# Scores, hop sum and elu worked on in PSUM, and low parts of the weights moved from GpSimd to VectorE, in a four-layer graph network

**Trace summary.** One profiled execution on the slowest core, in us unless ns is written; L12 is line 12 of the kernel. 1 busy time (PEld: TensorE's weight loads), 2 busy tenths in 40 slices (PEclk: granted clock), 3 DMA queues, 4 the chain that ended last, 5 costly groups with the idle time before them and its releaser, 6 DMA issues. The chain is left out here.

```text
span 331.9 us, 7150 instructions; the slowest of 8 cores (324.8 to 331.9 us)
## 1 busy us (share of the span) xinstructions
PE 311.3 (94%) x2475; PEld 281.9 (85%) x2475; DVE 251.1 (76%) x719; ACT 170.5 (51%) x566; POOL 118.8 (36%) x134
## 2 busy tenths in 40 slices
PE   8997877799999999999999899899999999999996
PEld 3796767688998889889998799799999798898985
DVE  1579687989998999869998848987776446854663
ACT  2343341445634946239348454657653579217671
POOL 2487561302241721126404312436103247321351
PEclk9589585999999999999999999999999999999999
DMA  6845410010100100000000001100001000110001
GB/s 155 271 88 160 137 34 16 1 42 10 32 32 19 33 18 2 1 32 2 18 0 4 0 6 44 34 2 18 2 0 34 0 3 1 34 34 2 1 2 63
DMA packets 12828, 11.47 MB, mean 35 GB/s; under 512 B 885, under 2 KB 11898, under 8 KB 12794
## 3 DMA queue, kind: packets, MB, share of 16 engines
q1 hardware_dynamic: 12378, 10.76, 10.8%
q10 hardware_dynamic: 416, 0.27, 0.4%
HBM read 8.93 MB, written 2.10 MB: 33 GB/s over the span
## 5 line engine op out<-in xcount | busy, mean ns | idle before, releaser
L356 POOL TENSOR_TENSOR rstd<-veps,expo 128x2 f32<-128x2 f32 x32 | 23.3, 728 | 85.6 <-DVE veps L903 85.3
L646 ACT ACTIVATE area_a<-ps,row_max 128x128 f32<-128x128 f32 x128 | 45.6, 416 | 5.6 <-DVE row_max L1130 5.6
L385 POOL TENSOR_TENSOR area_a<-area_a,inv_exps 128x512 f32<-128x512 f32 x32 | 33.0, 1043 | 22.2 <-DVE inv_exps L1135 22.2
L646 ACT ACTIVATION_READ_ACCUMULATOR area_a<-ps,row_max 128x1 f32 x128 | 32.8, 257 | 0.0
L908 DVE TENSOR_SCALAR hn<-x,mv,rstd 128x256 f32<-128x256 f32 x64 | 30.5, 520 | 2.6 <-POOL rstd L356 2.3
L1555 PE MATMUL ps<-k_hi,h_lo 128*128 128x256 f32 (+1 forms) x96 | 27.4, 332 | 3.5 <-DVE h_lo L912 3.5
L1555 PE MATMUL ps<-k_lo,h_hi 128*128 128x256 f32 (+1 forms) x96 | 29.3, 315 | 1.1 <-DVE edge L970 0.9
L895 DVE BATCH_NORM_STATS2 stats<-x 128x6 f32<-128x256 f32 x64 | 23.8, 413 | 6.7 <-DMA x<-x 6.6
L1555 PE MATMUL ps<-k_hi,h_hi 128*128 128x256 f32 (+1 forms) x96 | 28.4, 305 | 0.0
L1130 DVE TENSOR_REDUCE row_max<-ps 128x4 f32<-128x512 f32 x32 | 21.3, 680 | 8.5 <-PE ps L1555 8.4
L1555 PEld LDWEIGHTS ps<-k_lo,h_hi 128*128 128x128 f32 x96 | 20.6, 215 | 2.7 <-issue 1.4
(11 more groups left out here) (175 smaller groups left out, 965.4 us busy)
## 6 DMA issues: line engine op xcount, KB each, us to landing
x<-x SPq DMA_DIRECT2D x8, 256.0 KB, 2.8
out_x<-x SPq DMA_DIRECT2D x8, 256.0 KB, 2.1
area_a<-l_wqkv SPq DMA_DIRECT2D x3, 512.0 KB, 5.1
adj_ij<-adj SPq DMA_DIRECT2D x8, 128.0 KB, 2.2
adj_ji<-adj_t SPq DMA_DIRECT2D x8, 128.0 KB, 2.2
area_b<-l_wk SPq DMA_DIRECT2D x3, 256.0 KB, 6.4
area_c<-l_w SPq DMA_DIRECT2D x2, 256.0 KB, 5.4
area_c<-l_wout SPq DMA_DIRECT2D x1, 512.0 KB, 4.0
```

The lines of the kernel that those rows point to most:

```text
L356: gp.tensor_tensor(rstd[k][n % 2][:, :], veps[k][n % 2][:, :], expo[:, :], ALU.pow).then_inc(sem[f"rstd{k}"], 1)
L385: gp.tensor_tensor(half(exps, q), half(exps, q), half(inv_exps, q).unsqueeze(2).broadcast_to([P, HALF, N]), ALU.mult)\
L646: e = act.activation(half(exps, q)[:, i, :], bank(f"dots{q}", n)[:, i * N:(i + 1) * N], ACT.Exp, bias=half(row_max, q)[:, i:i + 1], accum_ ...
```

**Starting point.**

| what | value |
| --- | --- |
| time, median of 3 runs | 333.68 us |
| profiled execution, its time | 333.67 us |
| its span (slowest core, core 6) | 331.9 us |
| spans of the eight cores | 324.8 to 331.9 us |
| mean granted clock, core 5 and core 6 | 1.000 and 0.959 |
| TensorE busy (core 6) | 311.3 us, 94% |
| VectorE busy | 251.1 us, 76% |
| ScalarE busy | 170.5 us, 51% |
| GpSimd busy | 118.8 us, 36% |

**Computes.**

```python
# x: (128, 128, 256), adj: (128, 128, 128), all float32; D = 256
h = relu(layernorm(x))                                  # layer 0: attention hops
e = leaky_relu(sj[:, None, :] + si[:, :, None] + ab, 0.2)      # sj, si: columns of (h @ Wv + bv) @ aw
alpha = adj * exp(e);  T = alpha / (alpha.sum(-1, keepdims=True) + 1e-12)
x = x + relu(h @ Wk[0] + T @ h @ Wk[1] + T @ T @ h @ Wk[2] + bk.sum(0))
h = relu(layernorm(x))                                  # layer 1: graph attention
Wh = h @ W;  e = leaky_relu(Wh @ a1 + (Wh @ a2).T, 0.2)
att = softmax(where(adj > 0.5, e, -9e15), axis=1)
x = x + elu(att @ Wh)
h = relu(layernorm(x))                                  # layer 2: three graph convolutions
y = relu(adj @ (h @ W1) + b1);  y = relu(adj @ (y @ W2) + b2)
x = x + adj @ (y @ W3) + b3
h = relu(layernorm(x))                                  # layer 3: 8 heads of 64
q, k, v = split(h @ W_qkv);  m2 = mask_i & mask_j
attn = 0.33 * softmax(where(m2, q @ k.T / 8, -big)) + 0.33 * where(m2, adj, 0) + 0.33 * exp(-where(m2, adj, big))
x = x + (attn @ v) @ W_out + b_out
```

**Modification.** The scores of layer 0 and layer 1 stay in their PSUM bank: ScalarE adds the row's score and applies the slope there in one Prelu per graph, layer 0's exponential is written in place, and VectorE reads the bank in the transition and in the mask. The row's score of layer 0 is made on ScalarE. The hop sum gets its bias in PSUM and the residual sum reads it there; elu's positive part stays in PSUM and its negative part is made on ScalarE. The third normalisation is applied with its maximum by ScalarE, with a shift from VectorE, and the aggregation on TensorE takes graph by graph. The low parts of ten weights go from GpSimd to VectorE. The two loads of ScalarE's queue go to the queue of SyncE, ahead of the first `x`, and the loads have another order. The number of zero products before the first transpose is 9 instead of 2. The lists of steps of all engines and the table of banks are made anew for this; only the heads of some of the lists are shown.

```diff
+            def load_columns():
+                sp.dma_start(cols[:, :], att_cols).then_inc(sem["att_in"], 16)
+
+            def load_wv_t():
+                sp.dma_start(wv_t[:, :, :], by_chunk(l0_wv_t)).then_inc(sem["att_in"], 16)
 
...
             load_bias_rows()
+            load_wv_t()
+            load_columns()
             load_x(1)
+            load_weight("k0")
             load_weight("k2")
+            load_x(2)
+            load_weight("g3")
+            load_weight("k1")
+            load_x(3)
+            load_w1_t()
+            load_adj_t(1)
+            load_weight("g2")
+            load_adj(1)
             load_weight("g1")
-            load_weight("k0")
-            load_x(2)
-            load_adj(1)
-            load_weight("k1")
+            load_adj_t(2)
             load_masks()
...
             power(0, 1)
-            low_part("g1", D)
-            low_part("k0", D)
             power(0, 2)
-            low_part("k1", D)
+            power(0, 3)
+            distance(1)
             masks(1)
-            power(0, 3)
             masks(2)
-            low_part("w1", D)
-            distance(1)
-            low_part("wq", INNER)
             power(1, 1)
-            low_part("g3", D)
-            low_part("g2", D)
+            power(0, 4)
             distance(2)
-            power(0, 4)
-            low_part("wk", INNER)
-            low_part("wv", INNER)
...
+            def f_row_logit(n):
+                if n == 1:
+                    act.wait_ge(*upto("c0", 1))
+                again(act, "leaky0", n, 1)
+                act.wait_ge(*upto("sup2", n))
+                act.activation(row_logit[:, :], sup2[:, :, D], ACT.Identity, bias=c0[:, 0:1]).then_inc(sem["row_logit"], 1)
+
             def f_exp0(n):
+                scores = bank("COL_LOGITS0", n)[:, 0:G * N]
+                act.wait_ge(*upto("row_logit", n))
+                act.wait_ge(*upto("COL_LOGITS0", n))
+                for g in range(G):
+                    last = act.activation(scores[:, g * N:(g + 1) * N], scores[:, g * N:(g + 1) * N], ACT.Prelu,
+                                          bias=row_logit[:, g:g + 1], alpha=SLOPE)
+                last.then_inc(sem["leaky0"], 1)
                 act.wait_ge(*upto("leaky0", n))
-                act.activation(edge0[:, :, :], edge0[:, :, :], ACT.Exp).then_inc(sem["exp0"], 1)
+                act.activation(scores, scores, ACT.Exp).then_inc(sem["exp0"], 1)
 
...
+            def f_logits1(n):
+                act.wait_ge(*upto("COL_LOGITS1", n))
+                for g in range(G):
+                    scores = bank("COL_LOGITS1", n)[:, g * N:(g + 1) * N]
+                    last = act.activation(scores, scores, ACT.Prelu, bias=wh_logits[:, g, 0:1], alpha=SLOPE)
+                last.then_inc(sem["logits1"], 1)
+
...
+            def f_neg(n):
+                again(act, "x2", n, 1)
+                act.wait_ge(*upto("H_PRIME", n))
+                act.activation(neg_part[:, :, :], bank("H_PRIME", n).rearrange("p (g d) -> p g d", g=G), ACT.Relu, scale=-1.0)\
+                    .then_inc(sem["neg"], 1)
+
             def f_elu(n):
-                act.wait_ge(sem["parts"], 2 * n - 1)
-                act.activation(neg_part[:, :, :], neg_part[:, :, :], ACT.Exp).then_inc(sem["exp_neg"], 1)
+                act.wait_ge(*upto("neg", n))
+                act.activation(neg_part[:, :, :], neg_part[:, :, :], ACT.Exp, scale=-1.0).then_inc(sem["exp_neg"], 1)
 
...
+            def f_apply2(n):
+
+                again(act, "ZT", n, 1)
+                act.wait_ge(*upto("shift", n))
+                for g in range(G):
+                    act.activation(hn2[:, g, :], x2[:, g, :], ACT.Relu, bias=shift[:, n % 2, g:g + 1],
+                                   scale=rstd[2][n % 2][:, g:g + 1]).then_inc(sem["hn2"], 1)
 
...
-            act.dma_start(cols[:, :], att_cols).then_inc(sem["att_in"], 16)
-            act.dma_start(wv_t[:, :, :], by_chunk(l0_wv_t)).then_inc(sem["att_in"], 16)
...
+            def norm_shift(k, n):
+                dve.wait_ge(*upto(f"rstd{k}", n))
+                for g in range(G):
+                    last = dve.tensor_scalar(shift[:, n % 2, g:g + 1], mv[k][n % 2][:, g, 0:1], rstd[k][n % 2][:, g:g + 1], -1.0,
+                                             ALU.mult, ALU.mult)
+                last.then_inc(sem["shift"], 1)
+
...
-            def f_row_logit(n):
-                dve.wait_ge(*upto("c0", 1))
-                dve.wait_ge(*upto("sup2", n))
-                dve.tensor_scalar(row_logit[:, :], sup2[:, :, D], c0[:, 0:1], None, ALU.add).then_inc(sem["row_logit"], 1)
-
-            def f_logits0(n):
+            def f_transition(n):
                 again(dve, "TRANS_T", n, 1)
-                dve.wait_ge(*upto("COL_LOGITS0", n))
-                dve.wait_ge(*upto("row_logit", n))
-                for g in range(G):
-                    z = dve.tensor_scalar(edge0[:, g, :], bank("COL_LOGITS0", n)[:, g * N:(g + 1) * N], row_logit[:, g:g + 1], None, ALU.add)
-                z.then_inc(sem["leaky0"], 1)
-
-            def f_leaky0(n):
-                dve.wait_ge(sem["leaky0"], 2 * n - 1)
-                dve.scalar_tensor_tensor(edge0[:, :, :], edge0[:, :, :], SLOPE, edge0[:, :, :], ALU.mult, ALU.max)\
-                    .then_inc(sem["leaky0"], 1)
-
-            def f_transition(n):
                 dve.wait_ge(*upto("exp0", n))
                 dve.wait_ge(*adj_in(n))
                 for g in range(G):
-                    a = dve.tensor_tensor_reduce(out=edge0[:, g, :], in0=edge0[:, g, :], in1=adj_ij[n % 2][:, g, :], scale=1.0,
+                    a = dve.tensor_tensor_reduce(out=edge0[:, g, :], in0=bank("COL_LOGITS0", n)[:, g * N:(g + 1) * N], in1=adj_ij[n % 2][:, g, :], scale=1.0,
                                                  scalar=0.0, op0=ALU.mult, op1=ALU.add, accum_out=row_sum[:, g:g + 1])
                 a.then_inc(sem["trans"], 1)
                 dve.wait_ge(sem["trans"], 4 * n - 3)
...
                 a.then_inc(sem["trans"], 1)
 
             def f_hops(n):
-                dve.wait_ge(*upto("bias_rows", 1))
+                if n == 1:
+                    dve.wait_ge(*upto("bias_rows", 1))
+                dve.wait_ge(*upto("AGG0", n))
+                summed = bank("AGG0", n).rearrange("p (g d) -> p g d", g=G)
+                dve.tensor_tensor(summed, summed, per_graph(bsum), ALU.add).then_inc(sem["hops"], 1)
+
+            def f_x1(n):
                 again(dve, "parts", n, 3)
-                dve.wait_ge(*upto("AGG0", n))
-                dve.tensor_tensor(x1(n)[:, :, :], bank("AGG0", n).rearrange("p (g d) -> p g d", g=G), per_graph(bsum), ALU.add)\
-                    .then_inc(sem["hops"], 1)
-
-            def f_x1(n):
                 dve.wait_ge(*upto("hops", n))
-                dve.scalar_tensor_tensor(x1(n)[:, :, :], x1(n)[:, :, :], 0.0, x0(n)[:, :, :], ALU.max, ALU.add)\
-                    .then_inc(sem["x1"], 1)
+                dve.scalar_tensor_tensor(x1(n)[:, :, :], bank("AGG0", n).rearrange("p (g d) -> p g d", g=G), 0.0, x0(n)[:, :, :],
+                                         ALU.max, ALU.add).then_inc(sem["x1"], 1)
 
             def f_stats1(n):
                 dve.wait_ge(*upto("x1", n))
...
                     last = dve.tensor_copy(wh_logits[:, g, :], bank_of("WH", n, g)[:, D:EXT])
                 last.then_inc(sem["wh_logits"], 1)
 
-            def f_logits1(n):
+            def f_maxima1(n):
                 again(dve, "H_PRIME", n, 1)
-                dve.wait_ge(*upto("COL_LOGITS1", n))
-                for g in range(G):
-                    z = dve.tensor_scalar(edge1[:, g, :], bank("COL_LOGITS1", n)[:, g * N:(g + 1) * N], wh_logits[:, g, 0:1], None, ALU.add)
-                z.then_inc(sem["logits1"], 1)
-
-            def f_maxima1(n):
+                dve.wait_ge(*upto("cap", n))
                 dve.wait_ge(*upto("logits1", n))
-                dve.scalar_tensor_tensor(edge1[:, :, :], edge1[:, :, :], SLOPE, edge1[:, :, :], ALU.mult, ALU.max)\
-                    .then_inc(sem["masked1"], 1)
-                dve.wait_ge(sem["masked1"], 2 * n - 1)
-                dve.wait_ge(*upto("cap", n))
-                dve.scalar_tensor_tensor(edge1[:, :, :], cap[:, :, :], NEG_INF, edge1[:, :, :], ALU.add, ALU.min)\
-                    .then_inc(sem["masked1"], 1)
-                dve.wait_ge(sem["masked1"], 2 * n)
+                scores = bank("COL_LOGITS1", n)[:, 0:G * N].rearrange("p (g n) -> p g n", g=G)
+                dve.scalar_tensor_tensor(edge1[:, :, :], cap[:, :, :], NEG_INF, scores, ALU.add, ALU.min).then_inc(sem["masked1"], 1)
+                dve.wait_ge(*upto("masked1", n))
                 dve.tensor_reduce(neg_max1[:, :], edge1[:, :, :], AX.X, ALU.max, negate=True).then_inc(sem["neg_max1"], 1)
 
             def f_att1(n):
...
                     w = dve.tensor_scalar(edge1[:, g, :], edge1[:, g, :], inv_sum1[:, g:g + 1], None, ALU.mult)
                 w.then_inc(sem["att1"], 1)
 
```

(362 more changed lines are left out.)

1179 lines of the change are left out of this document (462 added, 717 removed), and 53 rows, old and new, of the table BANK.

**After the run.** The kernel now needs 5.2% less time.

The kernel after takes 316.25 us (median of 4 runs, 316.15 to 316.62) against 333.69 us; the ratio is 0.948, 95% interval 0.9461 to 0.9498. That is 17.4 us, faster than the 323 us forecast and inside the range, 0.8 us from its lower end.

The account below looks back on a forecast made before the run. TensorE was taken to bound the kernel from 60 us on, with a nearly full VectorE before. Gains of 4 to 6, 2 and 3 us, less about 1 us, were written as 333.7 - 10 = 323 us, range 315.5 to 330 us.

Parts of the forecast that it names:

- Where TensorE had room: TensorE on the full-clock core: at most about 6 us after 60 us; 13 us idle from 10 to 60 us behind VectorE.
- its first term: Idle TensorE time before 60 us: 4 to 6 us expected back.
- the stretched passes: VectorE before 60 us: slow passes should shorten as GpSimd's wide ones vanish; leaky pass 939 ns early against 613; gain unsized.
- 13 us of removed work: VectorE before 60 us: about four pairs' scores and two pairs' rest leave, near 13 us, outweighing the low parts.
- VectorE's relief: VectorE over all pairs: some 4 us per pair, 32 us in all, moved mostly to ScalarE, under half busy before 60 us.
- After 60 us: Idle TensorE time after 60 us: 2 us expected back.
- The clock: Granted clock: nine clock-keeping products instead of two, with fewer gaps behind, return about half its loss, 3 us.
- The loads on one queue and the longer row of products: Kernel start: first loads on one queue and the longer warm stretch cost about 1 us.
- The way to 337 us: VectorE's queue: late weights stop scores and normalisations, 9.6 us arrives before relief, low clock stays; near 337 us; slower 0.08.

**Why the prediction was right in direction and range, and where its sum fell short.**

**The cause.** 17.4 us came from two parts. First, the low parts of the weights no longer run on GpSimd beside VectorE: moved alone in the kernel before they gave 5.6 us (328.09 us), put back alone in the kernel after they cost 7.1 us (323.39 us), and put back beside the old arithmetic in the new order they cost 5.8 us (347.93 for 342.15 us). About half of the 5.6 us is won on cores at full clock (325.4 to 322.5 us) and half on the slow ones, whose granted clock between 10 and 60 us rose from 0.73 at the lowest to 0.87. Second, the remaining 12 us are the arithmetic moved off VectorE together with an order of steps made for it. Neither works by itself: the moved arithmetic in the old order, with the low parts moved too, took 333.42 us and, with seven of its steps placed better, 326.25 us; the new order with the old arithmetic took 342.15 us, 25.9 more than after. Of those 12 us, working in PSUM is 2.0 (318.26 us without it) and seven more zero products at most about 0.8 (317.05 us with two, by intervals that overlap). The well-placed arithmetic by itself is 1.8 us (328.09 to 326.25). Some 7 us, from 326.25 to 318.26 less the products, lie in the new lists of TensorE and the others, the table of banks and the order of loads; these were not tried one by one, so how the 7 us divide stays open.

**Where TensorE had room.** The prediction said that TensorE, 98% busy after 60 us, could give at most 6 us there, and that 13 us of idle time between 10 and 60 us stood behind a nearly full VectorE. This held: 8.4 us were won before 60 us and 3.2 after, on cores at full clock.

**The sum.** The prediction added 4 to 6 us before 60 us, 2 us after it and 3 us of clock, less 1 us of cost, and wrote 333.7 - 10 = 323 us. The 10 takes the upper end of its first term, and the difference is 323.7; with the middle of the term it is 324.7. Measured on the cores, the terms are 8.4, 3.2 and 3.5 us, with the cost inside the 8.4. Another 1.7 us is TensorE's shorter busy time, which the sum put at nothing and whose cause wasn't looked for. Every gain came out larger than its term, so the time lies near the lower end of the range.

**The step that was mis-sized: the stretched passes.** The prediction put 9.6 us of low parts against 13 us of removed work before 60 us and took 4 to 6 us back; that VectorE's passes would shorten when GpSimd's wide ones vanish stood there without a size. Yet it was the larger: about 11.3 us of VectorE's 46.5 us in that stretch were passes drawn out beside GpSimd, two of them 4.90 us for 0.73. So the ten low parts, about 9.3 us on VectorE, cost it nothing: over the span its busy time stayed at 251.0 us when they alone were moved. The 13 us of removed work were too high: on core 5 of before, the moved operations took 9.6 us between 10 and 60 us, their stretch included, as layer 1's scores of only one pair were worked on by then. By these two sizes alone the removal would have done no more than make room for the low parts. The Trainium skill, page "SBUF — State Buffer", section "SBUF: two separate sides", calls the port pair that VectorE and GpSimd share "an exclusive lock, not a bandwidth split", which the one that starts first holds for the whole instruction, for VectorE's instructions with two SBUF inputs and its 2-port modes. The trace agrees: the two drawn-out passes end 0.14 us and the mask 0.28 us after the end of GpSimd's subtraction beside them.

**VectorE's relief.** The prediction took 32 us of arithmetic off VectorE. Its busy time fell from 251.1 to 222.9 us with 9.3 us of low parts added, so 37.5 us left, some of it stretching (the prediction took 0.61 us for each leaky maximum; layer 1's took 0.42); ScalarE rose by 22.8 us. It also took for granted that this relief turns into less idle time of TensorE, whatever the order of steps. That step fails by itself: in the old order, 26 us less of VectorE made the kernel 5.3 us slower than the low parts alone had (333.42 for 328.09 us), since the results came late from ScalarE's list, and TensorE waited 6.5 us for two of the moved steps.

**After 60 us** 2 us were foreseen and 3.2 came. **The clock** was to give 3 us through nine products and fewer gaps; the slowest core's lag behind a full-clock core fell by 3.5 us, but the products gave at most some 0.8 of it. Most of it, 2.6 us, was there when only the low parts were moved, with the old two products: the size was right, the products as its source were not. **The loads on one queue and the longer row of products** were to cost 1 us: the first product with a weight starts at 12.36 us on core 3 for 11.02 on core 5 of before, 1.3 us later. The products don't seem to be what delays it, as with two of them it starts no earlier, at 12.99 us, on a core at the lower clock.

**The way to 337 us**, weights landing late and stopping VectorE's list, did not come: VectorE waited 2.5 us in all for one high part, that of layer 1's weight, and TensorE's products for none of the low parts (its weight loads 0.8 us for one, as before).

**What to carry to other kernels.**

Before moving work to an idle GpSimd, compare the same VectorE pass beside its instructions and away from them: a free-looking 2.4 us subtraction there cost the engine that set the pace up to 2.1 us each, and the whole set was cheaper on VectorE, where it took half as long. Where engines run fixed lists, moved work is worth what its place in the new list makes of it; place each step where the trace shows its input ready, and judge the move only then (here 333.4 against 326.3 us for the same work). And an order that was made for one split of the work can't be judged with another: here the new order took 342.15 us with the old split and 316.25 us with its own.

**What the runs showed of the hardware.**

A 128x256 normalisation pass from SBUF takes 0.40 us by its shortest and up to 2.56 us beside a 128x1024 subtraction on GpSimd. Three of those four subtractions took 2.35 to 2.39 us and one 2.82 us on core 5 of before; the same subtraction on VectorE takes 1.22 us. Not every pass of VectorE suffers: the 64 statistics passes over 128x256 on that core took 395 to 429 ns, those beside low parts included. The normalisation passes of core 5 of before and of core 3 of after (duration in ns, shortest, median, longest):

```profile
L908 DVE TENSOR_SCALAR hn<-x,mv,rstd x64: 400/408/2556, 9.0 to 291.8; 128x256 f32<-128x256 f32 x64
```

```profile
L972 DVE TENSOR_SCALAR hn<-x,mv,rstd x48: 398/407/852, 10.4 to 278.1; 128x256 f32<-128x256 f32 x48
```

The median hardly moves, 408 to 407 ns; only the longest do, so a look at the typical pass would have missed the effect, and the mean in the early stretch (935 against 432 ns) shows it. A slope in place in PSUM, 128x128, takes ScalarE 0.35 us, about the 0.34 us that the addition alone took VectorE.
